# Settling and mixture-of-experts of a graph layer, from two stages to one interleaved stage

## The edit

The groups are now of four tiles (13 groups). Settling, experts and output are one stage. Each engine runs one static list of slots: in a slot it does its part of at most one expert tile and then one small piece of settling. A round r has eight slots; it brings group r through its first layers, group r-1 through the choice of experts. Expert tile 0 is in round 3, slot 4; tiles 0 to 83 run beside settling, tiles 84 to 104 after it.

- After each group's counts, eight more *full* tiles are listed (`list_tiles`), from rows that are already scattered; the last list takes the rest, with partly filled tiles.
- The region in SBUF no longer holds W1. Each expert tile's W1 (1 MB) is loaded from DRAM, two buffers, in four transfers of 32 partitions; the VectorE copy is gone.
- x2 is stored to `out`, the additions go to `out`, and the output stage is gone.
- The hidden product has one PSUM buffer of two banks (was two such buffers), the turned attention sums two banks (was four), and logits, ranks and counts share one bank.

```diff
-GROUPS = [(0, 6), (6, 12), (12, 18), (18, 24), (24, 30), (30, 36), (36, 42), (42, 48), (48, 49)]
+GROUPS = [(t, min(t + 4, NTILE)) for t in range(0, NTILE, 4)]
+STEPS, LEAD, LATE = 8, 3, 4
+PHASES = len(GROUPS) - 2
...
+        def slots():
+            for r in range(G + 1):
+                for s in range(STEPS):
+                    i = STEPS * (r - LEAD) + s - LATE
+                    yield (i if i >= 0 else None), r, s
+            for i in range(STEPS * (G + 1 - LEAD) - LATE, EXP_TILES):
+                yield i, None, None
...
         @block.gpsimd
+            def add(i):
+                b = i % 2
+                if phase_begins(i):
+                    stored = groups_before(phase(i))
+                    for g in range(max(0, stored - 3), stored):
+                        pool.wait_ge(x2_stored[g % 3], 16 * (g // 3 + 1))
+                pool.wait_ge(y_done, i + 1)
+                if i > 0:
+                    pool.wait_ge(y_added[1 - b], 16 * ((i + 1) // 2))
+                nc.gpsimd.indirect_dma_start(out, bass.IndirectOffsetOnAxis(node[:, i % 4, :], 0), ys[:, b, :], None,
+                                             bounds_check=N - 1, oob_is_err=False, compute_op=ALU.add).then_inc(y_added[b], 16)
+
+            for i, r, s in slots():
+                if i is not None and i > 0:
+                    add(i - 1)
+                if r is not None and r >= 1:
+                    if s == 3:
+                        number_nodes(r - 1)
+                    if s == 5:
+                        scatter(r - 1, 0, 2)
+                    if s == 6:
+                        scatter(r - 1, 2, 5)
+                    if s == 7:
+                        scatter(r - 1, 5, 8)
...
         @block.sync
+            def load_rows(i):
+                b = i % 2
+                if phase_begins(i):
+                    f = phase(i)
+                    sp.wait_ge(table_made, f + 1)
+                    for g in range(groups_before(f) - 2, groups_before(f)):
+                        sp.wait_ge(scattered[g % 2], scattered_by(g))
...
+                wait(sp, xsT_made, i - 1)
+                for c in range(C):
+                    sp.dma_start(xs[c * Q:(c + 1) * Q, b, :] ...).then_inc(xs_loaded[b], 16)
+
+            def load_w1(i):
+                b = i % 2
+                e = expert_of(sp, i)
+                wait(sp, h_ready, 2 * (i - 1))
+                for c in range(C):
+                    sp.dma_start(w1s[c * Q:(c + 1) * Q, b, :, :],
+                                 W1[bass.ds(e, 1), c * KD * Q:(c + 1) * KD * Q, :].rearrange("o (k i) n -> i (o k) n", i=Q)
+                                 ).then_inc(w1_loaded[b], 16)
...
+                if i is not None:
+                    if i + 3 < EXP_TILES:
+                        load_rows(i + 3)
+                    if i + 2 < EXP_TILES:
+                        load_w1(i + 2)
+                        load_side(i + 2)
+                if r is not None:
+                    if s == 3 and 1 <= r and r + 2 < G:
+                        load(r + 2)
+                    if s == 7 and r < G:
+                        store(r)
...
         @block.vector
+                if i is not None:
+                    if i > 0:
+                        finish(i - 1)
+                    meta(i)
+                    if i + 2 < EXP_TILES:
+                        turn_x(i + 2)
+                if s == 0 and r < G:
+                    shape(r)
+                if s == 1 and r + 1 < G:
+                    first_half(r + 1, 0)
+                if s == 3 and r >= 1:
+                    choose(r - 1)
+                if s == 4 and r + 1 < G:
+                    first_half(r + 1, 1)
+                    spread(r + 1)
+                if s == 5 and r >= 1:
+                    settle_slots(r - 1)
...
+                if s == 6 and r < G:
+                    second_half(r)
+                if s == 7:
+                    if r < G:
+                        spread2(r)
+                    if r >= 2:
+                        list_tiles(r - 1)      # some 20 small operations, one waiting for the other
+                    if r < G:
+                        scale(r)
...
         @block.tensor
+            def up(i):
+                b = i % 2
+                pe.wait_ge(w1_loaded[b], 16 * C * (i // 2 + 1))
+                pe.wait_ge(xsT_made, i + 1)
+                for n in range(2):
+                    wait(pe, gelu_done, 2 * (i - 1) + n + 1)
...
+            for i, r, s in slots():
+                if i is not None:
+                    up(i)
+                    if i > 0:
+                        down(i - 1)
+                if s == 0:
+                    for j in pair_of(r + 1, 0):
+                        turn(j)
+                if s == 1:
+                    for j in pair_of(r - 1, 0):
+                        flip(j)
+                if s == 2:
+                    ...                        # flip, logit, turn
+                if s == 3:
+                    ...                        # logit
+                if s == 4 and r >= 1:
+                    ranks(r - 1)
+            down(EXP_TILES - 1)
```

More of the change, by code:

```diff
@@ L46 @@
 CHUNKS = [(0, 1), (1, 3), (3, 7), (7, 14), (14, 21), (21, 28), (28, 35), (35, 42), (42, 48), (48, 49)]
-GROUPS = [(0, 6), (6, 12), (12, 18), (18, 24), (24, 30), (30, 36), (36, 42), (42, 48), (48, 49)]
+GROUPS = [(t, min(t + 4, NTILE)) for t in range(0, NTILE, 4)]
+STEPS, LEAD, LATE = 8, 3, 4
+PHASES = len(GROUPS) - 2
+assert all((2 * P * GROUPS[f + 1][1] - E * (P - 1)) / P > STEPS * (f + 1) - 1 for f in range(PHASES))
 class Link:
@@ L851, in settle_stage @@
         SIZES = sorted({t1 - t0 for t0, t1 in GROUPS})
+        MH = KF // 2
+        Q = 32
+        C = P // Q
         def sets(g):
@@ L859, in settle_stage, with pair_of @@
         first_pair = [sum(len(sets(h)) for h in range(g)) for g in range(G + 1)]
+        def pair_of(g, h):
+            return [j for j in range(first_pair[g], first_pair[g + 1])][h:h + 1] if 0 <= g < G else []
         def rows(t):
@@ L912, in settle_stage @@
         size = sb("size", [P, E])
-        end = sb("end", [P, E])
+        taken = sb("taken", [P, E])
+        base = sb("base", [P, E])
+        end = sb("end", [P, E + 1])
         delta = sb("delta", [P, E])
         zero = sb("zero", [P, E])
[L916 to L921, removed]
+        REST = EXP_TILES - STEPS * PHASES
+        over = sb("over", [P, REST, E])
+        number = sb("number", [P, REST])
+        shift = sb("shift", [P, REST])
+        w1s = low[:, 0:2 * KD * FF].rearrange("p (b k n) -> p b k n", b=2, k=KD)
+        hT = low[:, 2 * KD * FF:2 * KD * FF + 2 * KF * P].rearrange("p (b m n) -> p b m n", b=2, m=KF)
+        TURNED = 2 * KD * FF + 2 * KF * P
+        b2b = sb("b2b", [P, E * D])
+        b1_rows = sb("b1_rows", [E * KF, P])
+        b1T = sb("b1T", [P, E * KF])
+        xs = sb("xs", [P, 2, D])
+        side = sb("side", [P, 2, XR - D])
+        xsT = sb("xsT", [P, 2, D])
+        same = sb("same_x", [P, 2, 1])
+        first_part = sb("first_part", [P, 2, 1])
+        gate = sb("gate", [P, 4, 1])
+        node = sb("node", [P, 4, 1], I32)
+        yb = sb("yb", [P, 2, D])
+        ys = sb("ys", [P, 2, D])
+        psF = psum("psF", (P, 2, 512))
+        psX = psum("psX")
         psR = psum("psR")
+        psH = psum("psH_x", (P, 2, 512))
+        psY = psum("psY", (P, 2, 512))
+        R_L, R_R, R_T = 0, 128, 256
         ident_made = sem("ident_made_s")
@@ L951, in settle_stage @@
         scattered = [sem(f"scattered{b}") for b in range(2)]
-        totals_ready = sem("totals_ready")
-        counts_ready = sem("counts_ready")
+        totals_read = sem("totals_read")
+        table_made = sem("table_made")
         padded = sem("padded")
+        b1_loaded = sem("b1_loaded")
+        b2_loaded = sem("b2_loaded")
+        b1_turned = sem("b1_turned")
+        b1_copied = sem("b1_copied")
+        xs_loaded = [sem(f"xs_loaded{b}") for b in range(2)]
+        side_loaded = [sem(f"side_loaded{b}") for b in range(2)]
+        w1_loaded = [sem(f"w1_loaded{b}") for b in range(2)]
+        xsT_made = sem("xsT_made")
+        h_ready = sem("h_ready")
+        gelu_done = sem("gelu_done")
+        sides_made = sem("sides_made")
+        part_made = sem("part_made")
+        gate_made = sem("gate_made")
+        y_ready = sem("y_ready")
+        y_read = sem("y_read")
+        y_done = sem("y_done")
+        y_added = [sem(f"y_added{b}") for b in range(2)]
         block = ctx.enter_context(nc.Block())
@@ L978, in _, with number_nodes @@
                                     pattern=[[1, P]], channel_multiplier=-1).then_inc(tri_made, 1)
-            for g, (t0, t1) in enumerate(GROUPS):
-                R, q = rows(t0), t0 % ORING
+            def number_nodes(g):
+                t0, t1 = GROUPS[g]
+                q = t0 % ORING
                 if g >= 2:
@@ L986, in _, with scatter @@
                 pool.wait_ge(ids_made, g + 1)
+            def scatter(g, a, b):
```

(209 more changed lines are left out.)

377 lines of the change are left out of this document (117 added, 260 removed).

## The program it belongs to

```python
def layer(x, src, dst, ...):                    # x: (6250, 256); 106250 edges, sorted by dst
    # graph attention, 8 heads of 32, on h = layernorm(x)
    hh = (h @ W).reshape(n, 8, 32)
    e = exp(leaky_relu(s_src[src] + s_dst[dst]) - segment_max)
    out = segment_sum(hh[src] * (e / denom[dst])) + h
    x2 = x + elu(layernorm(out) * gamma + beta)

    # 8 experts, top 2 of them for each node, on xf = layernorm(x2)
    top_w, top_i = top_k(xf @ Wg + bg, 2);  top_w = softmax(top_w)
    for e in range(8):                          # W1[e]: 256x1024, W2[e]: 1024x256
        ffn += w_dense[:, e] * (gelu(xf @ W1[e] + b1[e]) @ W2[e] + b2[e])
    return x2 + ffn
```

## Where the time went without the edit

| | before |
|---|---|
| device time, median of 3 (range) | 2270.13 us (2267.78 to 2270.26) |
| profiled execution: time, span | 2268.62 us, 2265.9 us |
| PE, DVE, ACT, POOL busy | 84%, 62%, 48%, 48% |
| mean granted TensorE clock, whole span | 0.895 |
| DMA packets, MB, mean GB/s | 316110, 216.66, 96 |
| window 2240 to 2266 us, copy to the output | no engine busy, DMA share 0.74, 246 GB/s |
| L1531 copy of W1 on VectorE | x105, 1226 ns each |
| L1455 addition by indirect DMA | x105, 1557 ns to issue each, 3.8 us from issue to landing |

### Profiler output for the unedited kernel

One profiled execution on the slowest core, in us unless ns is written; L12 is line 12 of the kernel. 1 busy time (PEld: TensorE's weight loads), 2 busy tenths in 40 slices (PEclk: granted clock), 3 DMA queues, 4 the chain that ended last, 5 costly groups with the idle time before them and its releaser, 6 DMA issues. The chain is left out here.

```text
span 2265.9 us, 52640 instructions
## 1 busy us (share of the span) xinstructions
PE 1903.9 (84%) x13107; PEld 1513.0 (67%) x13108; DVE 1397.3 (62%) x4829; ACT 1078.6 (48%) x2373; POOL 1098.2 (48%) x1130
## 2 busy tenths in 40 slices
PE   6468998998999999889985455269999999999993
PEld 5346666666666666666653344269999999999993
DVE  5257777777777777777776998524444444444441
ACT  3346666665665666666654555223333333333331
POOL 1377777777777777777750245612222222222221
PEclk9779999999999999999996555589999999999997
DMA  5444444444444444444436754322222222222224
GB/s 171 124 117 115 113 114 111 115 115 111 116 110 112 114 109 116 114 111 112 112 89 141 197 181 145 114 46 38 38 38 38 37 37 38 37 37 37 37 37 127
DMA packets 316110, 216.66 MB, mean 96 GB/s; under 512 B 229373, under 2 KB 283241, under 8 KB 315677
## 3 DMA queue, kind: packets, MB, share of 16 engines
q0 software_dynamic: 60144, 139.29, 25.3%
q1 hardware_dynamic: 249089, 65.61, 14.6%
q10 hardware_dynamic: 6828, 11.21, 1.5%
HBM read 175.35 MB, written 48.07 MB: 99 GB/s over the span
## 5 line engine op out<-in xcount | busy, mean ns | idle before, releaser
L561 POOL DMA_INDIRECT region<-table,idx x832 | 809.1, 973 | 273.6 <-issue 222.9
L625 ACT COPY region<-psA 128x384 f32 x832 | 566.9, 681 | 371.9 <-DVE tmp L759 304.6
L823 PE MATMUL psA<-region 128*128 128x129 f32 x3328 | 608.5, 308 | 2.0 <-DVE region L749 1.8
L823 PEld LDWEIGHTS psA<-region 128*128 128x128 f32 x3328 | 461.7, 201 | 68.7 <-issue 30.9
L1485 ACT ACTIVATE hT<-psH_x,b1T 128x128 f32<-128x128 f32 x840 | 239.3, 368 | 489.9 <-PE psH_x L1571 489.9
L1455 POOL DMA_INDIRECT summed<-ys,node x105 | 163.5, 1557 | 588.9 <-DVE ys L1524 588.9
L1571 PEld LDWEIGHTS psH_x<-xT_x,w1s 128*128 128x128 f32 x3360 | 393.4, 193 | 12.0 <-issue 6.7
L1571 PE MATMUL psH_x<-xT_x,w1s 128*128 128x128 f32 x3360 | 394.0, 276 | 6.5 <-DVE w1s L1531 6.5
L1558 PE MATMUL psY<-region,hT 128*128 x1680 | 380.1, 379 | 0.7 <-DVE yb L1521 0.7
L1558 PEld LDWEIGHTS psY<-region,hT 128*128 128x128 f32 x1680 | 311.2, 190 | 39.0 <-issue 1.1
L823 PE MATMUL psA<-region,Eb 128*8 128x129 f32 x1664 | 333.8, 284 | 0.0
(11 more groups left out here) (212 smaller groups left out, 1583.9 us busy)
## 6 DMA issues: line engine op xcount, KB each, us to landing
region<-in_ffn_W SPq DMA_DIRECT2D x16, 1024.0 KB, 17.1
xs<-slot_rows SPq DMA_DIRECT2D x420, 32.0 KB, 1.8
sdw<-sdst SPq DMA_DIRECT2D x832, 6.0 KB
region<-table,idx POOLq DMA_INDIRECT x832
xr<-in_x SPq DMA_DIRECT2D x8, 768.0 KB, 6.6
summed<-xr SPq DMA_DIRECT2D x8, 768.0 KB, 4.7
table<-row SPq DMA_DIRECT2D x5, 924.0 KB
xt<-in_x ACTq DMA_DIRECT2D x5, 896.0 KB, 10.0
```

Of the source, the lines that this page charges most:

```text
L561: nc.gpsimd.indirect_dma_start(G[:, b, t, :], None, table, bass.IndirectOffsetOnAxis(idx[:, b, t:t + 1], 0)).then_inc(gathered[b], 16)
L625: nc.scalar.copy(acc[:, :, bass.ds(values[0][t % QT], P)], columns(t)[:, :, 0:P]).then_inc(acc_copied, 1)
L823: last = nc.tensor.matmul(out, lhs, S[:, b, t, :], start=True, stop=True)
```

## Measured

New time over old: 0.9377, so faster.

The changed kernel takes 2128.48 us (median of 4, 2124.39 to 2128.96) against 2268.95 us (2267.75 to 2270.26): 0.9377 of the time before, 95% interval 0.9361 to 0.9393. The profiled execution's span is 2127.2 us (before 2265.9) and the mean granted clock 0.936 (before 0.895).

What follows compares the result with a forecast made beforehand. VectorE's chain was taken to bound settling and TensorE the expert stage, with DMA as full as TensorE once merged. First tile 1305 + 689 + 151 + 8 for the last addition is 2153; predicted 2150 us, 2095 to 2230.

Steps and rivals of the forecast that it cites:

- its first term: Start of the experts: first tile multiplied near 1305 us, about 195 us earlier than 1502, with most settling behind TensorE's expert work.
- freeing it of the W1 copy: VectorE in the expert stage: the copy of W1 goes too, but was off the path; no gain was counted.
- The forecast's 0.7 us: TensorE beside settling: transposes and small matmuls, about 5 us per group of four at full clock, add 0.7 us per tile.
- The term that missed: DMA: Tiles beside settling: 7.8 us of DMA each, as full as TensorE, slowing additions; 8.2 us taken for 84 tiles (689).
- the 21 tiles after settling: Expert tiles left once settling is over: 7.2 us each, 151 us in all, with 7.0 us of DMA per tile.
- the price of W1: Streamed W1 of each expert tile: 1.05 MB at the bulk load's 205 GB/s costs 5.1 us of DMA.
- the step from two loads of 7.7 and 7.8 us to a tile of 8.2: Tiles beside settling: TensorE 7.7 us and DMA 7.8 us, yet 8.2 us taken per tile as chained additions slow down.
- the output copy: End of the kernel: the final copy's 26 us go.
- The forecast's strongest way to be slower: Expert tiles: W1 packets stretch rows and additions to 9.3 us per tile, stalls lower the clock; about 2280 us; slower 0.08.

## Looking back

### Why the prediction was right, and which term missed

**The main cause: experts now start while settling still goes on, on an engine that settling left idle.** Time from the start to the first expert product fell from 1491.2 to 1311.6 us. With the overlap alone undone, and all else of the change kept, the kernel took 2321.2 us against 2128.5: overlap is worth 193 us, more than the whole gain of 140 (2269.0 to 2128.5). The forecast had this as its first term, experts 195 us earlier, starting at 1305. They started at 1311.6, 6.6 us later than that, and 179.6 us earlier than before, not 195: the forecast had reckoned the old start back from 2240 us and come to 1502, where the trace has the first product at 1491.2 (its last one ended at 2232.1). Two delays are seen in the changed kernel's start: a group of four took 22.8 us in place of the 20 that were taken, and TensorE stood 6.0 us for the first W1. That W1 was issued at 1304.4, in SyncE's queue behind the tile's rows, for which SyncE had waited 8.9 us until they were scattered. W1 itself needs only the list of tiles, ready at 1296.3, but another order there wasn't tried. Of the 193 us, 244.5 are the earlier start, and 55.4 come back because settling's pieces are now among the tiles; the rest is at the end.

**TensorE sets the pace of the tiles.** The forecast put a tile beside settling at 7.7 us from TensorE's side: 7.03 us, and 0.7 for settling's transposes and small products at full clock. It measured 7.70. Taking the whole W1 stream away left it at 7.67, and adding a copy of 1.19 us on VectorE to each tile left the time at 2129.1 us: VectorE's time is not the limit, so that freeing it of the W1 copy brought nothing, as forecast. What the old copy cost by being waited for was 6.5 us, once, at the first tile.

The clock came back as well: the windows of the changed kernel show 1.00 where TensorE was without a gap, and 0.50 for settling by itself. Three kinds of settling's products in that kernel, first from 1225 to 1300 us at clock 0.50, then from 1345 to 1940 at 1.00:

```profile
L1561 PE MATMUL psF<-ident_s,region 128*128 128x128 f32 x30 | 10.3, 448 | 10.3 <-DVE o L1296 10.3
L1586 PE MATMUL psR<-wg,xT_s 128*128 128x8 f32 x32 | 7.2, 354 | 0.0
L1562 PE MATMUL psF<-ident_s,region 8*128 8x8 f32 x15 | 4.2, 279 | 0.0
...
L1561 PE MATMUL psF<-ident_s,region 128*128 128x128 f32 x56 | 12.9, 311 | 0.0
L1586 PE MATMUL psR<-wg,xT_s 128*128 128x8 f32 x144 | 17.2, 246 | 0.0
L1562 PE MATMUL psF<-ident_s,region 8*128 8x8 f32 x28 | 7.8, 277 | 0.0
```

So twice the clock made them 0.69 times as long (448 to 311 ns, 354 to 246), and the smallest not shorter at all (279, 277). The forecast's 0.7 us was right partly by luck. It came from 17 of 40 us busy, a stretch where settling was ending; the steady stretch of the kernel before is this:

```profile
1260.00:1360.00 100.00, 51.45 (x221) 41.16 (x219) 92.00 (x306) 52.95 (x102) 41.77 (x41) 0.50 0.58 186
```

By 17 of 40 a group of four has 7.3 us of products at half clock, by 51 of 100 it has 8.8. The forecast went on with 5 at full clock and gave no reason for that step. 8.8 x 0.69 is 6.1, about 0.76 us for each of eight tiles; the tiles became 0.67 us longer (7.03 to 7.70).

**The term that missed: DMA.** The prediction reckoned 7.8 us of DMA per tile beside TensorE's 7.7, and on account of that took 8.2 us, 689 us for 84 tiles. They took 645.5 (tile 84 begins at 1957.06). This is 44 us, twice the whole miss of 22 us (2150 forecast, 2128.5 measured). The 6.6 us at the start and 11 us in the 21 tiles after settling (162 in place of 151) went the other way, so that the forecast's closeness is in part luck.

Two parts of the DMA term were off. The first is the price of W1, 5.1 us of all engines, taken from its bulk load. In the stream the busy time is 0.90 x 7.70 = 6.9 us for everything in a tile, and without W1 it is 0.34 x 7.67 = 2.6: W1 takes 4.3 us. The other transfers had been put at 2.7, which was right. Why W1 was cheaper in the stream is not shown by any run. The second part is the step from two loads of 7.7 and 7.8 us to a tile of 8.2, for which the forecast had no number. With a quarter more W1 the two loads were closer than in the changed kernel, about 7.95 us of DMA (an estimate from the busy shares) beside 7.7 of TensorE, and a tile took 7.91 us (7.65 for the same tiles without the addition) and the kernel 2153.1. So DMA below TensorE's time cost next to nothing, 0.03 us per tile, and above it about its excess, with nothing on top for the two being nearly equal.

The Trainium skill, page "SBUF — State Buffer", section "Door 1: The DMA port swizzle", says that DMA bandwidth depends on how many of the 16 ports the target partitions reach, and that 32 partitions in a row reach 8 of them. The trace of the kernel before agrees in direction: W1, loaded 32 partitions at a time, moved at 205 GB/s with the engines at 1.03, while slices with W2 and x, over 128 partitions, reached 350 to 380 GB/s. No run here tells this from the difference in row length, 4 KB against 1 KB. In the stream, too, W1 comes 32 partitions at a time, yet its 1.05 MB took 4.3 us of the engines, as 244 GB/s would, so the partitions of one transfer don't settle the price alone.

**The end.** The forecast took 26 us for the output copy. With it removed alone from the old kernel, and x2 and the additions sent straight to the output, 2247.9 us were measured, 20 us less, and in the profiles the time from the last product to the end fell from 33.8 to 11.1 us. In the changed kernel it is 8.1 us, where the forecast had 8.

**What went uncounted.** The 21 tiles after settling were put at 7.2 us. They ran at 7.03, but a pause of 1.3 us at tile 84, and at tile 87 one of 7.35 us and a first product at the lowered clock (6.13 in place of 3.73 us), came in, and the last tile's down product stands alone at the end. At tile 87 SyncE issues eight padding transfers and waits for them, which the last listed rows need, and the next W1 stands behind them in its queue. A change of order in the queue only moved the pause to the next tile (2129.9 us).

**What the parts cost by themselves.** With the overlap undone, groups of four take 26.0 us, as long as groups of six took (25.7). 3.2 us of it came when the listing joined in: the first groups, before that, took 22.8. For the rest, VectorE was busy 20.4 us for a group of four (78.48 of 100 us) where it had been 23.7 for six (92.00 of 100). That fits chains of small operations whose length hardly depends on the group, but no run separates it. Everything but the overlap and the output cost 2321 - 2248 = 73 us against the old kernel with direct output: 62 by a later first expert product (1556.1 against 1493.8 us) and 11 in the tiles. Behind TensorE the 62 are not seen. The forecast's strongest way to be slower, tiles at 9.3 us under DMA contention and lost clock, was far off: even at a share of 0.99 a tile took 7.91 us and the clock stayed at 1.00 in that window (1400 to 1900 us).

### What to carry to other kernels

When one stage is a chain of small waits and the next is bound by one engine, count each engine's own work for one unit of the merged stage and take the longest; here a DMA share of 0.9 below it cost 0.03 us per tile. A restructuring that is slower by itself (here by 73 us) may be what makes the overlap possible, so measure it with the overlap, not alone. In a queue that works in order, keep a wait that serves a late phase off the queue that feeds the engine which sets the pace; here that is drawn from the 7.35 us pause at tile 87, and no run tried it.

### What the runs showed of the hardware that was not expected

- The DMA engines fed the tiles at a busy share of 0.90 at a cost of 2.4 us in 77 tiles (7.70 against 7.67 us without the stream of W1). With a quarter more W1 they were the limit, at a share of 0.99.
- The indirect additions, each waiting for the one before, kept up beside 1 MB of W1 per tile: from 1300 us on, TensorE's waits in the changed kernel name W1 and, once for 0.8 us, a copy of turned rows, never the additions.
- A pause of 7.35 us cost 2.4 us more in TensorE's next products, which took 6.13 us for what takes 3.73 at full clock; the granted clock was 0.50 from 1985 to 1990 us.
- The length of a pause alone did not decide this. With VectorE's copy added, the products behind a pause of 2.01 us took 5.47 us (granted clock 0.50 from 1960 to 1962); with a quarter more of W1, those behind a pause of 2.50 us took 3.84 (granted clock 1.00 throughout):

```profile
1958.09 5.47 PE L1617 MATMUL psH_x<-xsT,region 128*128 128x128 f32 x32 [2.01 <-DMA region<-in_ffn_W]
...
1976.94 3.84 PE L1616 MATMUL psH_x<-xsT,region 128*128 128x128 f32 x32 [2.50 <-DMA region<-in_ffn_W]
```

- Small float32 products gained less than the clock did: from clock 0.50 to 1.00 those of 128x128 went from 448 to 311 ns, those of 8x8 from 279 to 277.
